# Moving the gate/up scalings to ScalarE, ahead of them the quantisations, and two groups of loads to other places

### Which function is being tuned?

```python
def _quant_weight(w):
    scale = jnp.mean(jnp.abs(w)) + EPS
    return jnp.clip(jnp.round(w / scale), -1.0, 1.0), scale
def _quant_act(x):
    s = jnp.max(jnp.abs(x), axis=-1, keepdims=True) / 127.0 + EPS
    return jnp.clip(jnp.round(x / s), -128.0, 127.0), s
def _qlinear(x, w):
    wq, ws = _quant_weight(w)
    xq, xs = _quant_act(x)
    return jnp.einsum('bsi,oi->bso', xq, wq) * xs * ws
def ffn(x):
    gate = jax.nn.silu(_qlinear(x, w_gate))
    return _qlinear(gate * _qlinear(x, w_up), w_down)

xn = _layernorm(x, axis=-1)
x = x + attn(xn, wq, wk, wv, wo) + ffn(xn)   # attn: RoPE, causal softmax
```

### Which lines change?

In gate/up, the two scalings of PSUM go from VectorE (`tensor_scalar`) to ScalarE (`activation` with `Identity`), and the up to three quantisations stand ahead of a tile's scalings, product and maximum in program order instead of behind its store. In the down stage, slots 0 and 1 of `csb` are loaded from ScalarE's queue instead of SyncE's. `wo` is loaded in four column parts, and its load waits for the last Q projection instead of the end of attention. (Four small constants are added, of which only `zerov` is used.)

```diff
-        w.wait("G", "sT", c["sT"])
-        wo_ld = dma("G", wbig.ap().rearrange("p (c o) -> p c o", o=2048),
-                    wo_d.ap().rearrange("(c p) o -> p c o", p=128), "dW")
+        w.wait("G", "sT", wq_lastT)
+        wo_ld_og = []
+        for og in range(4):
+            wo_ld_og.append(dma(
+                "G",
+                wbig.ap().rearrange("p (c o) -> p c o", o=2048)[
+                    :, :, og * 512:(og + 1) * 512],
+                wo_d.ap().rearrange("(c p) o -> p c o", p=128)[
+                    :, :, og * 512:(og + 1) * 512],
+                "dW"))
...
-                w.wait("T", "dW", wo_ld)
+                w.wait("T", "dW", wo_ld_og[og])
...
                 guq_lastT[oc % 2] = umm
+                quant_pump(3, oc)
                 gf = xbuf[:, 0:512]
                 sgf = xbuf[:, 512:1024]
                 uf = xbuf[:, 1024:1536]
                 hsl = ti % 2
                 hout = f32a[:, hsl * 512:hsl * 512 + 512]
-                w.wait("V", "sT", gmm)
-                w.wait("V", "sS", sgf_freeV)
-                w.run("V", lambda e, b2=gb, t2=ti, g2=gf: e.tensor_scalar(
-                    g2, b2[:], sxwg[:, t2:t2 + 1], None, ALU.mult), inc="sV")
-                bfree[bname[id(gb)]] = c["sV"]
-                w.wait("S", "sV", c["sV"])
-                w.wait("S", "sV", hmul_prevV)
-                w.run("S", lambda e, g2=gf, s2=sgf: e.activation(s2, g2, AF.Silu),
-                      inc="sS")
-                silu_done = c["sS"]
-                sgf_freeV = silu_done
-                w.wait("V", "sT", umm)
-                w.run("V", lambda e, b2=ub, t2=ti, u2=uf: e.tensor_scalar(
-                    u2, b2[:], sxwu[:, t2:t2 + 1], None, ALU.mult))
-                w.run("V", lambda e: e.drain(), inc="sV")
-                bfree[bname[id(ub)]] = c["sV"]
-                w.wait("V", "sS", silu_done)
+                w.wait("S", "sT", gmm)
+                w.run("S", lambda e, b2=gb, t2=ti, g2=gf: e.activation(
+                    g2, b2[:], AF.Identity, bias=zerov[:],
+                    scale=sxwg[:, t2:t2 + 1]), inc="sS")
+                bfree[bname[id(gb)]] = ("sS", c["sS"])
+                w.run("S", lambda e: e.drain())
+                w.wait("S", "sV", hmax_prev[1 - hsl])
+                w.run("S", lambda e, g2=gf, s2=sgf: e.activation(s2, g2, AF.Silu))
+                w.run("S", lambda e: e.drain())
+                w.wait("S", "sT", umm)
+                w.run("S", lambda e, b2=ub, t2=ti, u2=uf: e.activation(
+                    u2, b2[:], AF.Identity, bias=zerov[:],
+                    scale=sxwu[:, t2:t2 + 1]), inc="sS")
+                bfree[bname[id(ub)]] = ("sS", c["sS"])
+                su_done = c["sS"]
+                w.wait("V", "sS", su_done)
                 w.wait("V", "dH%d" % hsl, hdma[hsl])
                 w.run("V", lambda e, ho=hout, s2=sgf, u2=uf: e.tensor_mul(ho, s2, u2))
                 w.run("V", lambda e: e.drain())
                 w.run("V", lambda e, o2=oc, t2=ti, ho=hout: e.reduce_max(
                     hmaxp[:, o2 * 16 + t2:o2 * 16 + t2 + 1], ho, axis=AXX,
                     apply_absolute_value=True), inc="sV")
-                hmul_prevV = c["sV"]
+                hmax_prev[hsl] = c["sV"]
                 w.wait("Y", "sV", c["sV"])
                 hdma[hsl] = dma("Y", h_d.ap()[:, ti * I + oc * 512:
                                               ti * I + (oc + 1) * 512], hout,
                                 "dH%d" % hsl)
-                quant_pump(3, oc)
...
                 def wd_issue(ic2, og2=og, tg2=tg):
                     ssl2 = ic2 % 4
-                    eng2 = "Y" if ssl2 < 2 else "G"
+                    eng2 = "S" if ssl2 < 2 else "G"
```

More of the change, by code:

```diff
@@ L140, in build_nc @@
     nt2 = A("nt2", [128, 3], F32)
+    zerov = A("zerov", [128, 1], F32)
+    onev = A("onev", [128, 1], F32)
+    magicv = A("magicv", [128, 1], F32)
+    negmagv = A("negmagv", [128, 1], F32)
     P = nc.alloc_psum_tensor
@@ L197, in plan @@
         w.run("V", lambda e: e.memset(c15v[:], 1.5))
+        w.run("V", lambda e: e.memset(zerov[:], 0.0))
+        w.run("V", lambda e: e.memset(onev[:], 1.0))
+        w.run("V", lambda e: e.memset(magicv[:], MAGIC))
+        w.run("V", lambda e: e.memset(negmagv[:], -MAGIC))
         w.run("V", lambda e: e.memset(atb[:], 0.0))
@@ L446, in plan @@
         rope_og = {0: 0, 1: 0}
+        wq_lastT = 0
         qb = tb[:, 4096:6144]
@@ L486, in plan @@
                 rope_og[og % 2] = c["sV"]
+            if i == NT - 1:
+                wq_lastT = c["sT"]
             rope_done = c["sV"]
@@ L808, in plan @@
         w.run("S", lambda e: e.preload_act_table(AF.Silu))
-        qslot_free = [0, 0]
+        qslot_free = [("sV", 0), ("sV", 0)]
         guq_lastT = [0, 0]
@@ L866, in quant_pump @@
                 qb2 = atb[:, 0:n2]
-                w.wait("Y", "sV", qslot_free[qsl])
+                qk, qv = qslot_free[qsl]
+                w.wait("Y", qk, qv)
                 qsn = "dP%d" % qsl
@@ L883, in quant_pump @@
                       inc="sV")
-                qslot_free[qsl] = c["sV"]
+                qslot_free[qsl] = ("sV", c["sV"])
                 if kind == "g" and a2 == DC - 1:
@@ L897, in quant_pump @@
                         "dD%d" % (idx % 2))
+        w.wait("S", "sV", c["sV"])
+        w.wait("S", "dY10", c["dY10"])
+        w.wait("S", "dY11", c["dY11"])
         quant_pump(40, -1)
@@ L902, in plan @@
         up_bank = [pB, pD]
-        bfree = {"pA": 0, "pB": 0, "pC": 0, "pD": 0}
+        bfree = {"pA": ("sV", 0), "pB": ("sV", 0), "pC": ("sV", 0),
+                 "pD": ("sV", 0)}
         bname = {id(pA): "pA", id(pB): "pB", id(pC): "pC", id(pD): "pD"}
         hdma = [0, 0]
-        sgf_freeV = 0
-        hmul_prevV = 0
+        hmax_prev = [0, 0]
         for oc in range(16):
@@ L915, in plan @@
                 w.wait("T", "sV", wg_ready[oc])
-                w.wait("T", "sV", bfree[bname[id(gb)]])
+                bk, bv = bfree[bname[id(gb)]]
+                w.wait("T", bk, bv)
                 for cc in range(DC):
@@ L924, in plan @@
                 w.wait("T", "sV", wu_ready[oc])
-                w.wait("T", "sV", bfree[bname[id(ub)]])
+                bk, bv = bfree[bname[id(ub)]]
+                w.wait("T", bk, bv)
                 for cc in range(DC):
@@ L975, in plan @@
         last_quant_V = c["sV"]
+        last_quant_S = c["sS"]
         w.run("S", lambda e: e.add_instruction(mybir.InstLoadActFuncSet(
@@ L1066, in wd_issue @@
                         w.wait(eng2, "sV", last_quant_V)
+                        w.wait(eng2, "sS", last_quant_S)
                         w.wait(eng2, "sT", last_p3b_mm)
```

### What did one profiled run look like?

How to read it: one execution, slowest core, us unless ns; L and a number is a source line. 1 busy time by engine, 2 the same in 40 slices (tenths; PEclk the granted TensorE clock), 3 DMA queues, 4 the chain that set the end, 5 groups by cost and what they waited for, 6 DMA issues and landing times.

```text
span 10360.5 us, 106131 instructions; the slowest of 8 cores (10283.1 to 10360.5 us)
## 1 busy us (share of the span) xinstructions
PE 5687.9 (55%) x29954; PEld 2963.2 (29%) x29954; DVE 3372.2 (33%) x6941; ACT 2148.6 (21%) x6679; POOL 297.1 (3%) x552
## 2 busy tenths in 40 slices
PE   2323444555556666605456666566666675565757
PEld 1111223334444444502112222222222232222222
DVE  2323333333333333300244444444444442112020
ACT  4443343444444444430000000000000000000000
POOL 0000000000000000000000000000000001111111
PEclk7665555555555555557778788788878888888979
DMA  6561111110000000163332222322222224444443
GB/s 153 160 164 45 45 35 41 31 31 27 27 27 27 23 27 21 29 194 108 136 95 89 89 87 87 94 88 90 88 92 92 87 74 136 129 127 140 120 139 116
DMA packets 361139, 883.66 MB, mean 85 GB/s; under 512 B 44929, under 2 KB 114690, under 8 KB 346114
## 3 DMA queue, kind: packets, MB, share of 16 engines
q1 hardware_dynamic: 267842, 570.65, 17.0%
q10 hardware_dynamic: 55296, 201.35, 6.3%
q0 software_dynamic: 37440, 104.89, 4.4%
HBM read 755.07 MB, written 159.39 MB: 88 GB/s over the span
## 4 chain that ended last, share of the span: by engine, by line
DMA 33%; PE 25%; DVE 19%; issue 13%; ACT 5%; DVEq 2%; SPq 1%; ACTq 1%; another core or an unknown queue 1%; POOL 0%; POOLq 0%
DMA wpre<-wgT 8%; DMA wpre<-wdT 8%; DMA csb<-wdq_s 7%; DMA wpre<-wuT 6%; PE pE L621 4%; DVE pbuf L626 3%; PE pA L522 3%; PE pC L639 3%; DVE xbuf L875 2%; PE pD L639 2%; DVE atb L878 2%; PE pA L471 1%; PE pA L758 1%; DVE hmaxp L959 1%; DVE f32a L957 1%
## 5 line engine op out<-in xcount | busy, mean ns | idle before, releaser
L946 ACT ACTIVATE xbuf<-xbuf 128x512 f32<-128x512 f32 x256 | 161.6, 631 | 3662.1 <-DVE xbuf L941 3662.1
L875 DVE TENSOR_SCALAR xbuf<-wpre,wsinv 128x512 f32<-128x512 f32 (+1 forms) x640 | 344.4, 538 | 1618.1 <-DMA wpre<-wdT 635.2
L621 PE MATMUL pE<-identb,pbuf 128*128 128x128 bf16 x3200 | 425.0, 306 | 453.2 <-DVE pbuf L604 446.4
L522 PE MATMUL pA<-ktdup,tb 64*128 64x128 bf16 x2176 | 355.9, 298 | 566.7 <-ACT pbuf L559 547.6
L1082 PE MATMUL pA<-csb,ktdup 128*128 128x512 bf16 x1024 | 399.5, 390 | 378.5 <-DMA csb<-wdq_s 369.5
L626 DVE COPY pbuf<-pE 128x1024 bf16<-128x1024 bf16 (+7 forms) x512 | 294.2, 575 | 920.6 <-PE pE L621 848.8
L918 PE MATMUL pA<-ktdup,wbig 128*128 128x512 bf16 x1024 | 331.9, 496 | 413.0 <-DVE xbuf L941 353.5
L261 PE MATMUL pE<-identb,tb 128*128 128x128 bf16 x896 | 102.2, 285 | 831.2 <-DVE tb L1039 337.7
L239 ACT ACTIVATE pjunk<-wpre 128x1024 bf16<-128x1024 f32 x384 | 406.0, 1057 | 711.0 <-DMA wpre<-wgT 306.5
L559 ACT ACTIVATE pbuf<-pA,negb 128x512 bf16<-128x512 f32 (+3 forms) x768 | 487.7, 635 | 64.8 <-PE pA L522 24.8
L918 PE MATMUL pC<-ktdup,wbig 128*128 128x512 bf16 x1024 | 321.5, 484 | 298.7 <-DVE xbuf L941 298.7
(11 more groups left out here) (159 smaller groups left out, 9214.6 us busy)
## 6 DMA issues: line engine op xcount, KB each, us to landing
wpre<-wgT ACTq DMA_DIRECT2D x128, 512.0 KB, 4.9
wpre<-wuT ACTq DMA_DIRECT2D x128, 512.0 KB, 4.1
wpre<-wdT ACTq DMA_DIRECT2D x128, 512.0 KB, 4.5
wpre<-wgT SPq DMA_DIRECT2D x256, 256.0 KB, 3.1
wpre<-wuT SPq DMA_DIRECT2D x256, 256.0 KB, 3.2
wpre<-wdT SPq DMA_DIRECT2D x128, 512.0 KB, 4.4
h_s<-f32a SPq DMA_DIRECT2D x256, 256.0 KB, 2.1
csb<-wdq_s POOLq DMA_DIRECT2D x512, 128.0 KB, 2.5
```

The source lines that it names most:

```text
L522: e.matmul(d2, q2, ktdup[p2 * 64:p2 * 64 + 64, (h2 // 4) * 2048 + jj * 128: (h2 // 4) * 2048 + (jj + 1) * 128], start=True, stop=True),
L621: w.run("T", lambda e, kk=k, g=g0, b2=bank: e.transpose(b2[:, kk * 128:(kk + 1) * 128], pf[:, (g + kk) * 128:(g + kk + 1) * 128], identb[: ...
L875: w.run("V", lambda e, s2=slot, q2=qa, ws=wsel, n3=n2: e.tensor_scalar(q2, s2[:, 0:n3], wsinv[:, ws:ws + 1], MAGIC, ALU.mult, ALU.add))
L946: w.run("S", lambda e, g2=gf, s2=sgf: e.activation(s2, g2, AF.Silu), inc="sS")
```

### How long did it take before?

| | before |
|---|---|
| time, median of 2 runs | 10388.78 us (10377.0 to 10400.57) |
| the profiled execution's own time | 10362.04 us |
| its span (slowest core; cores 10283.1 to 10360.5) | 10360.5 us |
| TensorE matmul busy | 5687.9 us (55%) |
| VectorE busy | 3372.2 us (33%) |
| ScalarE busy | 2148.6 us (21%) |
| GpSimd busy | 297.1 us (3%) |
| mean granted TensorE clock, this core | 0.698 |
| gate/up, first to last Silu | 5246.9 to 8534.8 us |

### Faster or slower?

New time over old: 0.949, so faster.

The changed kernel takes 9875.55 us (median of 9 runs, 9812.31 to 9900.31) against 10393.81 us (8 runs): ratio 0.949, 95% interval 0.9466 to 0.9515, about 518 us less. The forecast was 9,990 us, with a range from 9,860 us; the measured time lies 16 us above that lower end.

What follows compares the result with a forecast made beforehand. The prediction took a loop through VectorE and the load queue to pace gate/up, with no engine full. Savings of 310 (gate/up) + 60 (down) + 20 (prepass tail) = 390 us gave 9,990 us, range 9,860 to 10,110.

Steps and rivals of the forecast that it cites:

- A loop through VectorE and the load queue sets the pace of gate/up: Gate/up: no engine is full; next weight loads queue behind the h store, so VectorE idles 5.62 us for them.
- 1.65 us off each of 210 rounds with slices, 345 us: Gate/up: between quantisation and store only product and maximum remain, about 1.45 us instead of 3.14 us, in 210 quantising rounds.
- About 35 us back in slower landings: Gate/up: about 35 us of the 345 us gain lost because the loads come closer together and land later.
- Quantisations ahead of the scalings: Gate/up: a round's three quantisations are set ahead of both scalings, which move to ScalarE; no separate size given.
- The down stage, where the first load of an output group no longer waits in SyncE's queue: Down stage: load issued from ScalarE can wait ready at 12 group changes, about 9 us each, 108 us; 60 us net.
- the 48 us then taken off for slower issue from ScalarE: Down stage: issuing from ScalarE may cost up to 0.2 us more in each of 256 rounds of four loads.
- The prepass tail, freed of the late `wo` load: Prepass tail: earlier wo load stops delaying loads, about 25 us, partly returned in attention; counted as 20 us.
- The three terms: Net gains summed by the forecast: gate/up 310 us, down stage 60 us, prepass tail 20 us.
- The three deductions: Taken off: 35 us for slower gate/up landings, ScalarE's issue cost in down, part of the tail's 25 us returned in attention.

### Why was the prediction right, and where its sizes were off?

The main cause, shown by runs: in gate/up the next weight loads stand behind the h store in SyncE's queue, and that store waits for VectorE's product and maximum; so in a round with weight slices, what VectorE did between the last quantisation and the store delayed the next loads by as much. The change took the two scalings and the wait for Silu out of that stretch (3.14 to 1.44 us), and gate/up fell from 3355.5 to 2978.5 us (medians of the cores), 377 of about 518 us. The forecast named this cause and sized it too small; the measured time of 9875.55 us lies 16 us above the lower end of its range.

- **A loop through VectorE and the load queue sets the pace of gate/up: right.** With only the scalings moved, and nothing else of the change, the kernel took 0.9616 of the time before, 3.8% of the 5.1%. With three copies of 0.5 us put back on VectorE in the same place, gate/up took 3360.5 us, against 3035.0 us without them on the same chip; a round of gate or up slices paid 1.48 of the 1.50 us, one of `w_down` slices only 0.40 us, and why is open. And with the scalings left on VectorE but the h store issued from ScalarE's queue, so that the loads no longer stand behind it, the kernel took 0.924 of the time before, less than the change reaches (0.949); so neither VectorE's work as such nor the early freeing of PSUM banks was the limit. The Trainium skill says in "DMA: Bandwidth & Descriptors", section "Anatomy of one DMA — SWDGE (gpsimd) path", that a semaphore wait happens on the issuing sequencer before the DMA is dispatched; the trace agrees, with SyncE's next load issued 0.48 us after the store and the store 0.12 us after the maximum.
- **1.65 us off each of 210 rounds with slices, 345 us: right in size.** A round of three gate or up slices went from 12.88 to 11.26 us, 1.62 us; one of three `w_down` slices from 24.76 to 23.05 us, 1.71 us (core 6). The rounds without slices, which the forecast left out, gave some 12 to 20 us more (on core 6 222.1 us in 45 rounds, then 202.5 us in 46; in the median of the cores 214.7, then 202.8 us).
- **"About 35 us back in slower landings": too much.** VectorE's waits for these loads grew by 20 us (median of the cores; 1549.2 to 1569.0 us on core 6), while gate/up moved 102 GB/s in place of 89, and a gate or up load landed in 3.1 to 3.3 us (median) in both kernels. With this deduction the forecast gave gate/up 310 us; 377 us were measured.
- **Quantisations ahead of the scalings: nothing of it was counted, and nothing came.** In a loop it does not matter where a round is said to begin; gate/up took 3027 us with the quantisations behind the store and 3035 us with them ahead, on one chip.
- **The down stage, where the first load of an output group no longer waits in SyncE's queue: the mechanism was right, the deduction four times too large.** The pause of TensorE at each of 12 changes of output group fell from about 14.1 to 5.9 us, 99 us, near the 108 us forecast. Of the 48 us then taken off for slower issue from ScalarE, about a quarter showed: the stage as a whole is 86.5 us shorter, so 99 - 86.5 = 12.5 us were lost again, 0.05 us and not 0.2 us in each of 256 rounds of four loads. With these loads put back on SyncE's queue the stage was 84.5 us longer. The Trainium skill says in "DMA: Bandwidth & Descriptors", section "Issuing engines are not separate DMA queues", that issuing from several engines saves only time on the sequencer; the trace agrees in that the median landing is 2.5 us from either queue, but the other queue alone made each pause 8.2 us shorter, because the place in SyncE's order was behind four stores that wait for VectorE.
- **The prepass tail, freed of the late `wo` load: 20 us forecast, 34 us measured** (318.5 to 284.5 us). Attention did not lengthen (3598.0 to 3585.5 us), so the deduction for it was not needed. This term has no run of its own, but two of the kernels, on one chip, are alike up to the end of the tail except for this load: 320.0 us with the late one, 285.5 us with the early one. Whether its place or its four parts did it is open.

The three terms measure 377 + 86.5 + 34 = 497.5 us against 390 us forecast; the rest of the 518 us is of the size by which attention alone differs between cores (3586 to 3606 us before). The three deductions, 88 us together, were guesses without a row behind them, and no run shows the 0.2 us of ScalarE's issue; about 32 us of them came (20, 12 and nothing). That makes 56 of the 128 us by which the forecast was too small. Another 52 us are what gate/up saved beyond the 345 us counted, before the 20 us that came back, and of these the rounds without slices explain 12 to 20 us; the rest is not split further.

### What carries over to other kernels?

When no engine is full, look for the store that must wait for the last result and for the loads that stand behind it in the same in-order queue: there the work ahead of the store can be paid at its full length, and here it paid more to give the store another queue (0.924 of the time) than to shorten the work (0.9616). Take off a forecast only what a row shows: here the median landing of the loads hardly changed when 15% more bytes came in the same time. Where one round of a loop begins is a matter of naming: moving a whole block from its end to its start changed nothing here.

### What did the runs show of the hardware that was not expected?

- Scaling a PSUM bank of 128x512 costs ScalarE 0.78 us and VectorE 0.74 us: the move won by place, not by speed.
- Silu and Identity alternate on ScalarE with no more than 0.13 us between them: 5810.62, 5811.38 and 5812.05 are three starts in a row, of 0.63, 0.78 and 0.77 us. The Trainium skill says in "ScalarE: Activation LUTs", section "Table sets: the hidden batching unit", that cheap functions such as identity are in every table set; the trace agrees, as no table load stands between them; the changed kernel's only three, on core 6, start at 1.06, 4672.83 and 8103.96 us, all outside gate/up.
- The granted clock of TensorE, a mean over most of gate/up on one core each, went with the loop's pace, whoever freed the banks: 0.80 before, 0.85 after, 0.81 with the three copies back. With the store on ScalarE's queue it was 0.89:

```profile
5250.00:7700.00 2450.00, 1776.86 (x7432) 760.47 (x7584) 1419.91 (x2754) 149.24 (x237) 0.00 (x0) 0.89 0.39 117
```
